# The last attention step of a decoder kernel, written out by row tiles

## What was changed

Step 16 is taken out of the common `step` on SyncE, GpSimd, ScalarE and VectorE and written out apart as `last_step`. The last batch's rows go to `csq[:, 1]` (named `last_rows`), loaded when the second sums of the batch before are done, in place of `xrow`. In the last step each of the eight pairs of normalisation and row tile has its own variance, root and bias, in the order of `LAST`; the four row tiles have their own maxima and stores. On ScalarE the copies `ah` (the high halves) now stand ahead of `normalise(1, NB - 1)`, and the twelve `copy_turned` are placed otherwise; on TensorE `turn_weights` 8 to 11 move from the end of the step to before the context carry. The three stores of turned weights are issued ahead of the last rows' stores. The diff, cut (SyncE's old `if front` and `if back` cases, semaphores, and unchanged repeats are left out):

```diff
+        max_parts = sb("max_parts", [P, TT + 1])
+        last_rows = csq[:, 1]
+        LAST = [(0, 0), (0, 1), (1, 0), (0, 2), (1, 1), (0, 3), (1, 2), (1, 3)]
...
@sync, step
+                    if isinstance(s, int) and s == NB - 1:
+                        sp.wait_ge(y_ready[1], TT * s)
+                        sp.dma_start(last_rows, x[s]).then_inc(xrow_in, 16)
+                        store_turned(0)
+                    sp.wait_ge(norm_ready[1], TT * s)
+                    sp.dma_start(x2_dram[s - 1], xrow[:]).then_inc(x2_stored, 16)
...
-                step(NB, 0, False, True, False)
-                sp.wait_ge(x2_stored, 16 * NB)
+                store_turned(1)
+                store_turned(2)
+                for j in range(TT):
+                    sp.wait_ge(norm_ready[1], TT * (NB - 1) + j + 1)
+                    sp.dma_start(x2_dram[NB - 1][:, j], last_rows[:, j]).then_inc(x2_stored, 16)
+                sp.wait_ge(x2_stored, 16 * (NB - 1 + TT))
@gpsimd
-                step(NB, False, True)
+                for i, (n, j) in enumerate(LAST):
+                    pool.wait_ge(last_ve, i + 1)
+                    pool.tensor_tensor(rstd[n][:, j:j + 1], var_eps[n][:, j:j + 1], mhalf[:, j:j + 1], ALU.pow).then_inc(last_rstd, 1)
                 pool.wait_ge(const_dve, 8)
                 pool.partition_all_reduce(dtmp2[:, 0:1], dtmp2[:, 0:1], P, bass.bass_isa.ReduceOp.max).then_inc(const_pool, 1)
@scalar
+                def last_square(n, j):
+                    act.wait_ge(mean_ready[n], TT * (NB - 1) + j + 1)
...
+                def last_normalise(n, j):
+                    act.wait_ge(last_nmr, LAST.index((n, j)) + 1)
...
+                def last_step():
+                    copy_turned(range(0, 4))
+                    gate_tanh(NB, 0)
+                    copy_turned((4, 5))
+                    gate_tanh(NB, 1)
+                    squares(1, NB - 1, (0, 1))
+                    gate_tanh(NB, 2)
+                    squares(1, NB - 1, (2, 3))
+                    gate_tanh(NB, 3)
+                    for m in range(KC):
+                        act.wait_ge(mixed, KC * (NB - 1) + m + 1)
+                        act.activation(ah[:, m], att[:, m], ACT.Copy).then_inc(mh_ready, 1)
+                    normalise(1, NB - 1)
+                    copy_turned(range(6, 12))
+                    last_square(0, 0)
+                    last_normalise(0, 0)
+                    last_square(0, 1)
+                    last_square(1, 0)
+                    last_normalise(0, 1)
...
+                    last_normalise(1, 2)
+                    last_square(1, 3)
+                    last_normalise(1, 3)
@vector
+                def last_largest(j):
+                    dve.wait_ge(norm_ready[1], TT * (NB - 1) + j + 1)
+                    dve.tensor_reduce(max_parts[:, j:j + 1], last_rows[:, j], AX.X, ALU.max,
+                                      apply_absolute_value=True).then_inc(last_max, 1)
+                def last_step():
...
+                    add_v(NB, 3, 0)
+                    variance(1, NB - 1)
+                    for m in range(KC):
+                        dve.wait_ge(mh_ready, KC * (NB - 1) + m + 1)
+                        dve.tensor_tensor(al[:, m], att[:, m], ah[:, m].bitcast(F32), ALU.subtract).then_inc(ml_ready, 1)
+                    norm_bias(1, NB - 1)
+                    carried_sums(NB, 0)
+                    largest(NB - 1)
+                    dve.tensor_copy(max_parts[:, TT:], amax_x2[:]).then_inc(last_max, 1)
+                    last_sum(0)
+                    last_variance(0, 0)
+                    last_bias(0, 0)
+                    last_sum(1)
+                    last_product(0)
+                    last_variance(0, 1)
+                    last_bias(0, 1)
+                    last_variance(1, 0)
+                    last_sum(2)
+                    last_bias(1, 0)
+                    last_product(1)
+                    last_variance(0, 2)
+                    last_bias(0, 2)
+                    last_variance(1, 1)
+                    last_sum(3)
+                    last_bias(1, 1)
+                    last_largest(0)
+                    last_product(2)
...
+                    last_variance(1, 3)
+                    last_bias(1, 3)
+                    last_largest(2)
+                    last_largest(3)
+                    dve.wait_ge(last_max, TT + 1)
+                    dve.tensor_reduce(amax_x2[:], max_parts[:], AX.X, ALU.max).then_inc(amax_taken, 1)
@tensor, step
                     if not front:
-                        turn_weights(range(6, 8))
+                        turn_weights(range(6, 12))
...
-                    if not front:
-                        turn_weights(range(8, 12))
```

More of the change, by code:

```diff
@@ L223, in attention_phase @@
         const_pool, const_dve, const_act = sem("const_pool"), sem("const_dve"), sem("const_act")
+        last_ve, last_rstd, last_nmr, last_max = sem("last_ve"), sem("last_rstd"), sem("last_nmr"), sem("last_max")
         NPOOL = 16
@@ L252, in load_group, with step @@
                     sp.dma_start(group_raw[g], w_quant[g]).then_inc(group_in[g], 16)
-                def step(s, par, front, back, nxt, half=None):
-                    if front:
-                        sp.dma_start(csq[:, 1 - par], ctx_in[s]).then_inc(ctx_landed, 16)
+                def step(s, par, nxt, half=None):
+                    sp.dma_start(csq[:, 1 - par], ctx_in[s]).then_inc(ctx_landed, 16)
                     if isinstance(s, int) and s == NB - 1:
@@ L270, in step, with store_turned @@
                         load_xt(s + 1, 3)
-                    if not front:
[L272 to L281, removed]
+                    if isinstance(s, int) and s == NB - 1:
[4 more added lines that the diff above has]
+                    sp.dma_start(x2_dram[s - 1], xrow[:]).then_inc(x2_stored, 16)
+                    if not (isinstance(s, int) and s == NB - 1):
+                        sp.wait_ge(x2_stored, 16 * s)
+                        sp.wait_ge(amax_step_ready, s)
                         sp.dma_start(xrow[:], x[s]).then_inc(xrow_in, 16)
-                    if not front:
-                        sp.wait_ge(w_copied, WG * NG)
-                        sp.dma_start(w_ffn_t[2], group_out[2]).then_inc(w_stored, 16)
+                def store_turned(g):
+                    sp.wait_ge(w_copied, WG * (g + 1))
+                    sp.dma_start(w_ffn_t[g], group_out[g]).then_inc(w_stored, 16)
                 load_xt(0, 0)
@@ L306, in _ @@
                     for u in range(2):
-                        step(2 * i + 1 + u, 1 - u, True, True, True)
+                        step(2 * i + 1 + u, 1 - u, True)
                 for h in range(NHALF):
-                    step(FIRST + 1 + h, (FIRST + 1 + h) % 2, True, True, True, half=h)
-                step(NB - 1, 1, True, True, False)
-                step(NB, 0, False, True, False)
-                sp.wait_ge(x2_stored, 16 * NB)
+                    step(FIRST + 1 + h, (FIRST + 1 + h) % 2, True, half=h)
+                step(NB - 1, 1, False)
+                store_turned(1)
[4 more added lines that the diff above has]
+                sp.wait_ge(x2_stored, 16 * (NB - 1 + TT))
                 sp.wait_ge(w_stored, 16 * NG)
@@ L418, in step @@
                         weights_high(KC)
-                    if not front:
-                        copy_turned((0, 1))
                     if back:
@@ L430, in step @@
                         gate_tanh(s, 2)
-                    if not front:
-                        copy_turned((2, 3))
                     if back:
@@ L440, in step @@
                             act.activation(ah[:, m], att[:, m], ACT.Copy).then_inc(mh_ready, 1)
-                    if not front:
-                        copy_turned(range(4, 8))
                     if front:
@@ L466, in step @@
                         squares(0, s, (2, 3))
-                    if not front:
-                        copy_turned(range(8, 12))
                     if front:
@@ L474, in step @@
                         normalise(0, s)
+                def last_square(n, j):
+                    i = LAST.index((n, j))
+                    act.wait_ge(mean_ready[n], TT * (NB - 1) + j + 1)
+                    if i > 1:
+                        pn, pj = LAST[i - 2]
+                        act.wait_ge(squared[pn], TT * (NB - 1) + pj + 1)
+                    act.activation(squares_out[:, i % 2], last_rows[:, j], ACT.Square, bias=neg_mean[n][:, j:j + 1],
+                                   accum_out=sq_sum[n][:, j:j + 1]).then_inc(squared[n], 1)
+                def last_normalise(n, j):
+                    act.wait_ge(last_nmr, LAST.index((n, j)) + 1)
+                    act.activation(last_rows[:, j], last_rows[:, j], ACT.Identity, scale=rstd[n][:, j:j + 1],
+                                   bias=nmr[n][:, j:j + 1]).then_inc(norm_ready[n], 1)
+                def last_step():
[17 more added lines that the diff above has]
```

(64 more changed lines are left out.)

## What the kernel has to compute

```python
x = _layernorm(x + _L0_attn_ref(x, ...), axis=-1)              # first normalisation
x = _layernorm(x + _L0_xattn_ref(x, ctx_1024, ctx_1024), axis=-1)  # second; q * (scan of k * v)
x = _layernorm(x + _L0_ffn_ref(x, ...), axis=-1)

def act_qdq(x):                    # first line of _L0_ffn_ref: x = act_qdq(x)
    qmax = 2.0 ** (ACT_BITS - 1) - 1.0
    scale = jnp.maximum(jnp.max(jnp.abs(x)) / qmax, 1e-12)
    return jnp.clip(jnp.round(x / scale), -qmax - 1.0, qmax) * scale
```

## The kernel as it stood

| | us |
|---|---|
| median of 3 runs | 2690.22 |
| lowest to highest | 2690.13 to 2695.08 |
| the profiled execution | 2697.31 |
| its span | 2694.4 |
| PE (TensorE) busy | 2590.2 (96%) |
| DVE (VectorE) busy | 1987.5 (74%) |
| ACT (ScalarE) busy | 1361.6 (51%) |
| POOL (GpSimd) busy | 388.3 (14%) |

### One profiled run, no edit

One profiled execution on the slowest core, in us unless ns is written; L12 is line 12 of the kernel. 1 busy time (PEld: TensorE's weight loads), 2 busy tenths in 40 slices (PEclk: granted clock), 3 DMA queues, 4 the chain that ended last, 5 costly groups with the idle time before them and its releaser, 6 DMA issues.

```text
span 2694.4 us, 32819 instructions
## 1 busy us (share of the span) xinstructions
PE 2590.2 (96%) x11606; PEld 2170.2 (81%) x11606; DVE 1987.5 (74%) x2711; ACT 1361.6 (51%) x1726; POOL 388.3 (14%) x272
## 2 busy tenths in 40 slices
PE   7999999999999993999999999999999699999998
PEld 6888888888888873888888887888888578888886
DVE  7788888999999883555555567987777866666664
ACT  4455555555555554333333347888888622222222
POOL 0000000000000000000000002322222133333331
PEclk9999999999999996999999999999999899999999
DMA  4011221122221225555555547877777645555552
GB/s 180 8 63 62 78 90 74 62 78 86 78 78 70 86 94 195 172 187 187 187 187 187 187 157 280 288 260 262 258 256 249 236 167 216 205 211 215 215 217 98
DMA packets 146919, 435.59 MB, mean 162 GB/s; under 512 B 75056, under 2 KB 83504, under 8 KB 106288
## 3 DMA queue, kind: packets, MB, share of 16 engines
q1 hardware_dynamic: 144560, 418.16, 42.8%
q10 hardware_dynamic: 2304, 16.78, 1.5%
HBM read 237.77 MB, written 180.36 MB: 155 GB/s over the span
## 4 chain that ended last, share of the span: by engine, by line
PE 56%; DMA 2%; issue 1%; DVE 1%; ACT 1%; SPq 0%; POOL 0%; POOLq 0%; DVEq 0%; ACTq 0%
PE ff_ps L1823 13%; PE ff_ps L1825 13%; PE ff_ps L1824 13%; PE ff_ps L1875 6%; PE ff_ps L1877 6%; PE ff_ps L1876 6%; DMA ff_raw<-x_rows 0%; PE ff_ps L1833 0%; DMA ff_gs<-gate_ints 0%; DVE ff_sr L1745 0%; DMA ff_q<-x_ints 0%; DMA ff_raw<-gate_products 0%; DMA up_products<-ff_group 0%; DMA gate_products<-ff_group 0%; ACT ff_up_abs L1349 0%
## 5 line engine op out<-in xcount | busy, mean ns | idle before, releaser
L1823 PE MATMUL ff_ps<-ff_hi,ff_wh 128*128 128x512 f32 x1536 | 600.6, 391 | 45.6 <-DVE ff_lo L1537 41.8
L1824 PE MATMUL ff_ps<-ff_lo,ff_wh 128*128 128x512 f32 x1536 | 599.1, 390 | 0.0
L1825 PE MATMUL ff_ps<-ff_hi,ff_wl 128*128 128x512 f32 x1536 | 599.1, 390 | 0.0
L1360 ACT ACTIVATE ff_group<-ff_ps,ff_scales 128x512 f32<-128x512 f32 x384 | 257.9, 687 | 315.5 <-PE ff_ps L1825 304.6
L1823 PEld LDWEIGHTS ff_ps<-ff_hi,ff_wh 128*128 128x128 f32 x1536 | 289.2, 188 | 106.0 <-DVE ff_lo L1537 42.1
L1825 PEld LDWEIGHTS ff_ps<-ff_hi,ff_wl 128*128 128x128 f32 x1536 | 289.2, 188 | 60.4
L1824 PEld LDWEIGHTS ff_ps<-ff_lo,ff_wh 128*128 128x128 f32 x1536 | 289.3, 188 | 59.9
L1875 PE MATMUL ff_ps<-ff_wh,ff_hi 128*128 128x512 f32 x768 | 299.7, 390 | 25.6 <-DVE ff_lo L1761 23.6
L1877 PE MATMUL ff_ps<-ff_wh,ff_lo 128*128 128x512 f32 x768 | 299.3, 390 | 0.0
L1876 PE MATMUL ff_ps<-ff_wl,ff_hi 128*128 128x512 f32 x768 | 299.2, 390 | 0.0
L1551 DVE TENSOR_REDUCE ff_gate_max<-ff_group 128x2048 f32 (+1 forms) x48 | 109.8, 2286 | 209.4 <-ACT ff_group L1360 209.4
(11 more groups left out here) (224 smaller groups left out, 5027.3 us busy)
## 6 DMA issues: line engine op xcount, KB each, us to landing
gate_products<-ff_group SPq DMA_DIRECT2D x48, 1024.0 KB, 4.0
ff_raw<-gate_products SPq DMA_DIRECT2D x48, 1024.0 KB, 5.6
up_products<-ff_group SPq DMA_DIRECT2D x48, 1024.0 KB, 4.3
ff_raw<-up_products SPq DMA_DIRECT2D x48, 1024.0 KB, 9.3
gate_ints<-ff_gs SPq DMA_DIRECT2D x48, 512.0 KB, 2.7
ff_gs<-gate_ints SPq DMA_DIRECT2D x48, 512.0 KB, 9.9
xt_raw<-in_xT SPq DMA_DIRECT2D x64, 256.0 KB, 3.2
csq<-in_ctx_rows SPq DMA_DIRECT2D x16, 1024.0 KB, 7.2
```

The lines of the kernel that those rows point to most:

```text
L1360: act.activation(group[:, g, m * T:(m + 1) * T], out_ps[(GM * g + m) % 6][:], ACT.Copy, scale=s_x).then_inc(evacuated, 1)
L1823: pe.matmul(o, wh[:, m, k], hi[:, par, k], start=(k == 0), stop=False)
L1824: pe.matmul(o, wh[:, m, k], lo[:, par, k], start=False, stop=False)
L1825: mm = pe.matmul(o, wl[:, m, k], hi[:, par, k], start=False, stop=(k == KC - 1))
```

## On the chip

Run time stayed within half a per cent, down by 0.33%.

The changed kernel takes 2682.38 us (median of 5 runs, 2679.41 to 2685.97) against 2691.62 us before (5 runs, 2690.13 to 2695.08): a ratio of 0.9967 with a 95% interval from 0.9955 to 0.9978, or 9.24 us less, with 5.9 to 12.1 us inside the interval.

A forecast was written before the change was run, and what follows sets the result against it. The prediction took the end of the attention phase (1009 to 1048 us), on which the feed-forward phase's loading waits, as the bound. Gains of 2.6 + 4.7 + 0.9 = 8.2 us gave 2682.0 us, range 2677.5 to 2687.0.

The forecast's parts named there:

- only this stretch counts: End of attention, 1009 to 1048 us: all the change can win lies there; the feed-forward phase is unchanged.
- The first step: Before the last sum: early rows, earlier split and weight turns bring it from 1025.14 to near 1022.5 us, 2.6 us won.
- The second step: Last sum to store of the last rows: by tiles, 14.7 us becomes about 10 us, 4.7 us won.
- The third step: Drain, 1039.86 to 1047.72 us: only a quarter of the rows left, GpSimd's closing reduction still following; 0.9 us won.
- The feared way to the other side: VectorE stalls for eight 1.3 us root trips, GpSimd's fixed tail ends the phase: about 2692 us; no chance of its own.

## Afterwards

### Why the prediction was right, and where its sizes were off

The forecast was 2682.0 us, a gain of 8.2 us; the kernel took 2682.38 us, 9.24 us less than before. The main cause is that the end of the attention phase, on which everything waits, became 11.15 us shorter in the trace: the stretch from the first second sum of batch 14 to the feed-forward phase's first load went from 54.67 to 43.52 us, in three parts that the runs tell apart. (A first sum adds the output projection of one row tile to the last batch's rows, a second sum stands ahead of the second normalisation, and the split divides the gated values into high and low halves ahead of the projection.) With the tail run over all four row tiles at once and the third weight store behind the rows, as before, only the reordered front was left, and the stretch was 49.01 us: 5.66 us won, 5.41 of them up to the first sum. With the weight store early again it was 46.46 us: 2.55 us more won. With the tail by row tiles, which is the change, it is 43.52 us: 2.94 us more. In another order of the steps the shares could differ. The front's part also showed from the other side: with the rows late and the old order of the split, the tail by tiles kept, the stretch was 48.95 us, 5.43 us longer than with the change. What the moved weight turns on TensorE are worth inside the front was not tried alone.

That the time was met within 0.4 us is in part luck. All three sizes were too small, by 2.95 us together; but the median before came out at 2691.62 us, 1.40 us above the 2690.22 us that the forecast started from, and the timed gain was 1.91 us smaller than the one in the traces, which hold one execution of each kernel.

That only this stretch counts held: after it the two kernels need 1646.7 and 1646.5 us.

The first step, that rows loaded early into a free buffer, the split ahead of the old normalisation and weight turns in TensorE's gap bring the last sum 2.6 us forward, had the right mechanism and too small a size: it came 3.4 us forward (32.09 to 28.70 us into the stretch). The first sum came 5.3 us earlier, and what holds it back now is the maximum of the batch before, 2.29 us on VectorE. Of the 5.3 us the in-order waits took back 1.9 us: with the tail over all four tiles at once, the sums followed TensorE's pace, 6.82 us from first to last, and by tiles they took 8.71 us. With the load of the rows put behind the old batch's store again, on top of the old order of the split, VectorE waited 3.88 us for them and the stretch grew by 3.16 us; with that order alone put back it was 2.27 us longer than with the change.

The second step, that the tail of 14.7 us from the last sum to the last store becomes about 10 us, was mis-sized most: it became 8.30 us, so 6.4 us were won and not 4.7. The estimate took root trips of 1.3 us, from four-column roots; a one-column root took 0.55 us and not 1.01 us, and left VectorE idle 0.66 us and not 1.12 us. A trip, from one VectorE instruction to the next, was 0.82 us, so the last tile's two trips account for about 0.95 us of the 1.7 us; the rest lies in the allowance of about 3 us for stalls behind other tiles, which made 10 us out of terms that add up to 7 us.

The third step, 0.9 us from a shorter drain (from the issue of the last store of rows to the next phase's first load), measured 1.34 us net (7.86 to 6.52 us). It set two effects against each other, and both were there. The weight store that no longer follows the rows is worth 2.55 us: put back behind the rows, with the tail over all tiles at once, the drain went from 5.32 to 7.89 us. And GpSimd's closing reduction, whose result no later instruction reads and which starts 5.86 us behind its last root, has become what ends the phase: with it moved ahead of the roots the next phase began 3.80 us after the last store's issue instead of 6.52 us. The three terms sum to 11.15 us in the trace against 8.2 us forecast.

The feared way to the other side was eight root trips of 1.3 us in series on VectorE. They were real stalls, but smaller: six of the eight biases waited 0.66 us each for their root, 3.95 us in all and not 10.4 us, and the other two not at all, as VectorE had other tiles' work between. Three of the six waits, 1.98 us, lie ahead of the last sum, where the sums run 1.89 us slower than with the tail over all tiles; how much of the waits would have been idle time anyhow was not measured.

### What to carry to other kernels

Where phases meet at a barrier, cut the last stretch at its events (first sum, last sum, last store, next load) and ask at each which wait ends last; a change there can be sized piece by piece, and each piece tested by putting it back alone. A transfer that needs a buffer of the batch before, and a store that can be issued earlier, were each worth about as much (3.2 and 2.6 us) as the tile-by-tile tail (2.9 us) that took most of the code. Finer tiles shorten the tail but load the in-order engine: here they won 6.1 us behind the last sum and gave 1.9 us back ahead of it and 1.2 us in the drain, where another engine's fixed closing work had become the end.

### What the runs showed of the hardware that was not expected

GpSimd changes between its roots and a reduction across partitions at a price, in both directions. A reduction behind a root began 5.58 to 5.86 us after it in the kernels with the closing reduction at its place. With the reduction moved ahead of the roots, the root behind it began 7.26 us after it, and 4.74 us after its variance had been written (1010.78 us); in the changed kernel the first of these roots began 0.09 us after its variance. The next reduction behind the roots began 9.32 us after the instruction before. A second reduction began without such a gap (1031.27 and then 1033.08 us in the changed kernel, with the phase change between). The gaps hold no instruction of the profile, but ahead of them stand two short configuration instructions in GpSimd's queue; the views of two lines show them for the roots and for the next reduction of the kernel with the reduction first (line, engine, operation, count, least, median and longest time in ns, first and last start in us):

```profile
L368 POOL TENSOR_TENSOR rstd<-var_eps,mhalf x8: 549/550/590, 1015.5 to 1029.0; 128x1 f32<-128x1 f32 x8
L368 POOLq MODIFY_POOL_CONFIG  x2: 83/83/83, 1008.2 to 1008.3; - x2
...
L1380 POOLq MODIFY_POOL_CONFIG  x2: 11/11/11, 1034.7 to 1034.7; - x2
```

For the eight roots they come once, at 1008.2 us, and only the first root begins late in this way. The Trainium skill, in GPSIMD Engine Reference, section Instruction dispatch, says that such an instruction can load new code, and that the first call of a freshly loaded kernel pays about 6 us that no instruction of the profile shows. The gaps of 5.58 to 5.86 us ahead of the closing reductions agree with it; that of 9.32 us is longer, and of the 7.26 us the runs do not tell how much was the wait for the variance.

TensorE's granted clock fell in the kernel before in the gap that the change shortens. The windows of that kernel (stretch, length, busy times of PE, PEld, DVE, ACT and POOL, granted clock, DMA share, GB/s):

```profile
1009.40:1015.50 6.10, 6.10 (x14) 4.77 (x15) 4.91 (x6) 0.90 (x2) 0.00 (x0) 0.50 0.41 121
1015.50:1025.00 9.50, 8.49 (x36) 8.05 (x35) 2.47 (x9) 2.43 (x6) 0.00 (x0) 1.00 0.69 262
```

Behind 4.14 us of idle time the projection ran its first 6.1 us at 0.50, the lower of the two levels (1.2 GHz); in the changed kernel, with 1.37 us idle, the mean over the gap and the projection's start was 1.00:

```profile
1000.00:1010.00 10.00, 8.52 (x44) 7.73 (x42) 9.29 (x16) 7.83 (x14) 1.38 (x1) 1.00 0.27 111
```

With the split's old order put back, 2.11 us of idle time were followed by 5.19 us at 0.51; with the rows late besides, the same 2.11 us of idle time and the projection's first 1.20 us passed at 1.00 and 0.96, and only then came 3.57 us at 0.53. In the kernel before, the low clock did not hold back the first sum: that waited for the rows until 1018.32 us, and the projection's first two tiles had ended by then, at 1018.07 us.
